# A decoder layer with routed experts: the shared network moved into the cross-attention tiles, padding written at fixed rows, expert groups written out

**Profiler page.** How to read it: one execution, slowest core, us unless ns; L and a number is a source line. 1 busy time by engine, 2 the same in 40 slices (tenths; PEclk the granted TensorE clock), 3 DMA queues, 4 the chain that set the end, 5 groups by cost and what they waited for, 6 DMA issues and landing times.

```text
span 847.6 us, 19554 instructions
## 1 busy us (share of the span) xinstructions
PE 713.8 (84%) x4625; PEld 484.0 (57%) x4626; DVE 521.6 (62%) x1723; ACT 248.3 (29%) x519; POOL 412.8 (49%) x540
## 2 busy tenths in 40 slices
PE   6946868678778778789979999999999999997585
PEld 3524545435565556635446666666666666665374
DVE  5534777668778877564226666666666666665265
ACT  1213444235454444220102222222222222222012
POOL 2300555412776777675305555555555555555200
PEclk9985888579888988699989999999999999999798
DMA  8961111000222223436428989999999999986485
GB/s 278 308 211 26 27 25 24 10 15 15 86 86 80 87 85 110 154 130 220 166 78 187 206 186 205 205 206 204 207 207 204 205 208 206 205 202 119 93 262 167
DMA packets 101813, 125.13 MB, mean 148 GB/s; under 512 B 14865, under 2 KB 80897, under 8 KB 101634
## 3 DMA queue, kind: packets, MB, share of 16 engines
q1 hardware_dynamic: 56162, 68.58, 24.5%
q0 software_dynamic: 25152, 35.14, 23.1%
q10 hardware_dynamic: 20448, 20.77, 9.4%
HBM read 71.60 MB, written 50.74 MB: 144 GB/s over the span
## 4 chain that ended last, share of the span: by engine, by line
PE 45%; POOL 15%; SPq 13%; issue 11%; DVE 9%; DMA 3%; DVEq 2%; ACT 1%; ACTq 0%; POOLq 0%
PE ps L877 16%; PE ps L896 12%; POOL rows_d L467 7%; PE ps L887 5%; POOL ltmp L105 4%; SPq L318 4%; PE ps L867 3%; POOL lrs L106 3%; SPq L364 3%; PE ps L932 3%; SPq L329 2%; SPq L365 2%; DVEq L1217 1%; PE ps L743 1%; PE ps L754 1%
## 5 line engine op out<-in xcount | busy, mean ns | idle before, releaser
L489 POOL DMA_INDIRECT acc_d<-reg_q,toks x132 | 205.1, 1554 | 165.6 <-DVE reg_q L1250 153.4
L877 PE MATMUL ps<-wring,reg_q 128*128 x528 | 181.7, 467 | 1.2 <-DVE reg_q L1220 1.2
L896 PE MATMUL ps<-wring,reg_q 88*128 x528 | 136.6, 380 | 0.6 <-ACT reg_q L607 0.6
L896 PEld LDWEIGHTS ps<-wring,reg_q 88*128 88x128 f32 x528 | 99.4, 191 | 38.0 <-issue 7.8
L467 POOL DMA_INDIRECT rows_d<-x_sb,slot x96 | 93.7, 976 | 38.0 <-issue 25.0
L877 PEld LDWEIGHTS ps<-wring,reg_q 128*128 128x128 f32 x528 | 91.6, 194 | 30.2 <-issue 2.9
L1220 DVE COPY reg_q<-ps 128x256 f32<-128x256 f32 x132 | 56.0, 425 | 62.8 <-PE ps L867 60.1
L607 ACT ACTIVATE reg_q<-ps 88x256 f32<-88x256 f32 x132 | 50.2, 380 | 151.6 <-PE ps L887 103.1
L1250 DVE TENSOR_SCALAR reg_q<-ps,wcol 128x256 f32<-128x256 f32 x132 | 63.8, 483 | 30.9 <-PE ps L896 29.7
L611 ACT ACTIVATE reg_q<-ps 128x176 f32<-128x176 f32 x132 | 41.9, 318 | 123.6 <-PE ps L877 123.6
L1230 DVE TENSOR_TENSOR reg_q<-reg_q,ps 128x176 f32<-128x176 f32 x132 | 44.6, 338 | 41.9 <-ACT reg_q L611 41.5
(11 more groups left out here) (182 smaller groups left out, 1092.6 us busy)
## 6 DMA issues: line engine op xcount, KB each, us to landing
wring<-in_wgu SPq DMA_DIRECT2D x64, 352.0 KB
reg_q<-rows_d ACTq DMA_DIRECT2D x134, 136.0 KB
wring<-in_wdn SPq DMA_DIRECT2D x64, 176.0 KB
acc_d<-pad SPq DMA_DIRECT2D x68, 128.0 KB
wring<-acc_d SPq DMA_DIRECT2D x16, 512.0 KB, 4.6
rows_d<-pad SPq DMA_DIRECT2D x33, 136.0 KB
rows_d<-pad POOLq DMA_DIRECT2D x32, 136.0 KB, 2.1
acc_d<-reg_q,toks POOLq DMA_INDIRECT x132, 4.7
```

What stands on the lines that cost most here:

```text
L489: g.indirect_dma_start(out=acc_d[:, :], out_offset=bass.IndirectOffsetOnAxis(ap=toks[:, q:q + 1], axis=0), in_=y_sb[:, q, :], in_offset=No ...
L877: last = mm(ps[:, 2 + r, 0:2 * F], xgT[:, r, c * P:(c + 1) * P], wring[:, bass.ds(w_slot * W_SLOT + c * 2 * F, 2 * F)], start=(c == 0), st ...
L896: last = mm(ps[:, 6 + r, 0:D], actT[0:FH, r, c * P:(c + 1) * P], wring[0:FH, bass.ds(slots[0] * W_SLOT + WGU + c * D, D)], start=(c == 0), ...
```

**Old kernel.**

| what | value |
|---|---|
| time, median of 3 runs | 850.93 us (849.38 to 851.45) |
| the profiled execution, its time and its span | 849.2 us, 847.6 us |
| self attention, first scores of a tile in the chain to the end | about 65 to 178 us |
| one issue of a diagonal copy (L329) to the next | 0.64 us |
| one issue of a zero block (L318) to the next | 0.49 us |
| cross attention | about 178 to 364 us |
| one tile of it, from one normalized tile (L1043) to the next | 11.28 us (270.77 to 282.06) |
| shared network and padding up to the first expert block | 364 to 434 us |
| table: last padding issue to the first expert transpose | 422.92 to 434.15 us |
| expert blocks | 434 to about 792 us |
| two expert blocks inside the loop, and across a turn of it | 5.21 us, 5.48 us |
| TensorE, VectorE, GpSimd, ScalarE busy | 713.8, 521.6, 412.8, 248.3 us |

**Task.**

```python
x = _layernorm(x + self_attention(x))     # 16 heads of 16, alibi bias, 30*tanh(s/30), causal
x = _layernorm(x + cross_attention(x, ctx))  # 32 heads of 8, 8 key/value heads, no weights
x = _layernorm(x + ffn(x))

def ffn(x):                               # x: 2048 x 256
    scores = softmax(x @ gate_w.T)        # 64 experts
    topk_w, topk_ids = top_k(scores, 6)   # weights divided by their sum
    # each token goes through 6 of 64 experts, each 256 -> 2*176 -> 256
    routed = sum over its experts e: topk_w * (silu(g_e) * u_e) @ w_down[e].T
    # and through one shared network, 256 -> 2*352 -> 256
    shared = (silu(sg) * su) @ ws_down.T
    return routed + shared
```

**Change tried.** Three of the four groups of the shared network are done within cross-attention tiles, one part (one third of a group's gate and up product, or its down product) in each tile, in two halves; for the banks, both halves of a tile's scores now use banks 0 and 1, and the shared network banks 2 and 3. ScalarE computes one Silu in such a tile. The fourth group stays behind the tiles. The padding of expert `e` goes to its first 128 rows, `e * REGION`, written in self attention with four issues ahead of the diagonal copies of each tile from the third on, and the scatter waits for them. An expert's last block no longer runs over its end: it starts at most 128 rows ahead of it, overlaps the block before, and the rows that it has twice get weight 0. The sure groups of expert blocks are written out instead of a loop.

```diff
         def groups(eng, last, step):
             sure = T * TOPK // P // XS - 1
-            with eng.Fori(0, sure // 2) as pair:
-                for h in range(2):
-                    step(pair * 2 + (1 + h))
+            for n in range(1, sure):
+                step(n)
...
+            def pad_rows(e):
+                sp.dma_start(rows_d[e * REGION:e * REGION + P, :], pad[:]).then_inc(pads, 16)
+
             for i in range(2, NT):
+                for e in range(4):
+                    pad_rows((i - 2) * 4 + e)
                 q_tile(i, i % 2)
+            for e in range((NT - 2) * 4, NE):
+                pad_rows(e)
...
-            with sp.Fori(0, NE // 2) as e:
-                at_row = sp.value_load(offi[0:1, bass.ds(e, 1)], min_val=0, max_val=PAD_ROW)
-                sp.dma_start(rows_d[bass.ds(at_row, P), :], pad[:]).then_inc(pads, 16)
...
+            def shared_gate(n, f):
+                m = SFC[f][1]
+                sc.wait_ge(sg_mm, n * 3 + (f + 1))
+                wait(sc, sh_in, n * 3 + f)
+                a.activation(sgate_m[0:m, :], ps[0:m, 2, :], ACT.Silu).then_inc(sg_act, 1)
...  (ScalarE, end of cross_step)
+                n, f = divmod(i - GROUP - 1, GROUP)
+                if 0 <= n < GM and f < 3:
+                    shared_gate(n, f)
...  (TensorE, scores)
-                if not (isinstance(i, int) and i == 0):
-                    pe.wait_ge(xs_sub, (i - 1) * KC + c + 1)
+                wait(pe, xs_sub, i * KC + c)
-                        last = mm(ps[t, 2 * c + g, :], x1T[half, r, c, t], xkeys[r][half, c, :, t],
+                        last = mm(ps[t, g, :], x1T[half, r, c, t], xkeys[r][half, c, :, t],
...
+            def shared_half(i, u):
+                n, f = divmod(i - GROUP - 1, GROUP)
+                if not 0 <= n < GM:
+                    return
+                if f < 3:
+                    if u == 0:
+                        pe.wait_ge(x2T_in, (n + 1) * GROUP)
+                        wait(pe, sh_in, n * 3 + f)
+                    if f == 0:
+                        wait(pe, sd_ev, n * GROUP - 1 + u)
+                    shared_up(n, f, u, 2)
+                else:
+                    for j in range(2 * u, 2 * u + 2):
+                        pe.wait_ge(sh_in, n * 3 + 3)
+                        if u:
+                            pe.wait_ge(sd_ev, n * GROUP + j - 1)
+                        shared_down(n, j, 2 + j % 2, shid_m)
...  (TensorE, cross_step: shared_half(i, 0) ahead of the second scores, shared_half(i, 1) ahead of values(i, r, 1))
...  (VectorE, cross_step)
+            def shared_product(n, f):
+                m = SFC[f][1]
+                wait(ve, sd_mm, n * GROUP)
+                ve.wait_ge(sg_act, n * 3 + (f + 1))
+                v.tensor_tensor(shid_m[0:m, f, :], sgate_m[0:m, :], ps[0:m, 3, :], ALU.mult).then_inc(sh_in, 1)
...  (VectorE, table: the last block's row is capped, and the rows that it has twice are kept as a count)
+                t.then(v.tensor_tensor(capc[:, c:c + 1], capc[:, c:c + 1], cols[:, 2 + c:3 + c], ALU.min))
+                t.then(v.tensor_tensor(cols[:, 8 + c:9 + c], cols[:, 2 + c:3 + c], capc[:, c:c + 1], ALU.subtract))
...  (VectorE, ahead of the blocks: no expert matches a row that is there twice)
+            v.tensor_scalar(dupb, dupb, bi[:, 0:1], None, ALU.is_le).then_inc(eb_in, 1)
+            v.scalar_tensor_tensor(ebc, ebc, 2.0, dupb, ALU.add, ALU.mult).then_inc(eb_in, 1)
+            v.tensor_scalar(ebc, ebc, -2.0, None, ALU.add).then_inc(eb_in, 1)
```

More of the change, by code:

```diff
@@ L119, in decoder @@
         acc_d = nc.dram_tensor("acc_d", [XS * (T + P), D], F32, kind="Internal").ap()
-        tab_d = nc.dram_tensor("tab_d", [8, P], F32, kind="Internal").ap()
+        tab_d = nc.dram_tensor("tab_d", [10, P], F32, kind="Internal").ap()
         tabi_d = nc.dram_tensor("tabi_d", [8, P], I32, kind="Internal").ap()
@@ L181, in decoder @@
         wsd_sb = sb("wsd_sb", [P, 3, D])
+        GM = NT // GROUP - 1
+        at_shared = 3 * TOPK * NE + D + 8 * NE
+        shid_m = reg_q[:, at_shared:at_shared + 3 * N512].rearrange("p (f n) -> p f n", f=3)
+        sgate_m = reg_q[:, at_shared + 3 * N512:at_shared + 4 * N512]
         sgate = prob[:, :, :].rearrange("p r n -> p (r n)")[:, 0:3 * N512].rearrange("p (f n) -> p f n", f=3)
@@ L208, in decoder @@
         pre = [pre0, pre1]
-        cols, ns = sb("cols", [P, 8]), sb("ns", [P, 2])
-        tcol, tcoli = x1r[0:8, 0, 0:P], x1r[0:8, 0, P:2 * P].bitcast(I32)
+        cols, ns, cape, capc = sb("cols", [P, 10]), sb("ns", [P, 2]), sb("cape", [P, NE]), sb("capc", [P, 2])
+        tcol, tcoli = x1r[0:10, 0, 0:P], x1r[0:8, 0, P:2 * P].bitcast(I32)
         tab = bias[0:1, :, :].rearrange("p h s -> p (h s)").bitcast(I32)
-        offi, endi = (x1r[0:1, 1, n * NE:(n + 1) * NE].bitcast(I32) for n in range(2))
-        ebc = carve(2 * P)
+        endi = x1r[0:1, 1, 0:NE].bitcast(I32)
+        ebc, dupb = carve(2 * P), carve(2 * P)
         meta = carve(XS * (ROW - D)).rearrange("p (r n) -> p r n", r=XS)
@@ L246, in decoder @@
         rk_mm, rb_steps, rk_free, slot_in, scat = sem("rk_mm"), sem("rb_steps"), sem("rk_free"), sem("slot_in"), sem("scat")
-        tb_cols, tb_t, tb_row, tb_d, tb_in, tb_off, pads, pool_pads = (
-            sem(n) for n in ("tb_cols", "tb_t", "tb_row", "tb_d", "tb_in", "tb_off", "pads", "pool_pads"))
+        tb_cols, tb_t, tb_row, tb_d, tb_in, tb_dup, eb_in, pads = (
+            sem(n) for n in ("tb_cols", "tb_t", "tb_row", "tb_d", "tb_in", "tb_dup", "eb_in", "pads"))
         sg_mm, sg_act, sh_in, sd_mm, sd_ev = sem("sg_mm"), sem("sg_act"), sem("sh_in"), sem("sd_mm"), sem("sd_ev")
@@ L257, in decoder @@
             sem(n) for n in ("f_pair", "f_sum", "f_steps", "f_aggr", "f_newton", "f_stat", "f_out"))
-        N_PADS = XS * (T + P) // P + 1 + NE // 2
+        N_PADS = XS * (T + P) // P + 1 + NE
         RA_N, RB_N, XN_N = 5, 3, 3
@@ L276, in groups @@
             sure = T * TOPK // P // XS - 1
-            assert sure % 2 == 1
-            with eng.Fori(0, sure // 2) as pair:
-                for h in range(2):
-                    step(pair * 2 + (1 + h))
+            for n in range(1, sure):
+                step(n)
             with eng.Fori(sure, NB // XS - 1) as n:
@@ L361, in _ @@
                 weights(e, e)
-            sp.wait_ge(tb_off, 1)
-            with sp.Fori(0, NE // 2) as e:
-                at_row = sp.value_load(offi[0:1, bass.ds(e, 1)], min_val=0, max_val=PAD_ROW)
-                sp.dma_start(rows_d[bass.ds(at_row, P), :], pad[:]).then_inc(pads, 16)
             sp.wait_ge(tb_row, 2)
@@ L372, in _ @@
             sp.dma_start(ebc, tab_d[0:2, :].rearrange("(o a) n -> o (a n)", o=1).to_broadcast([P, 2 * P])).then_inc(tb_in, 16)
+            sp.dma_start(dupb, tab_d[8:10, :].rearrange("(o a) n -> o (a n)", o=1).to_broadcast([P, 2 * P])).then_inc(tb_dup, 16)
             for e in range(WS - 1):
@@ L465, in step @@
                     pool.wait_ge(x2_done, j + 1)
+                    if j == 0:
+                        pool.wait_ge(pads, 16 * N_PADS)
                     for k in range(TOPK):
@@ L473, in _ @@
                 step(i)
[L476 to L482, removed]
             def add_block(n, q):
@@ L569, in cross_step @@
                     a.activation(texp[:], top[:, 2:8], ACT.Exp, bias=lnmax[:, 0:1], accum_out=tsum[:]).then_inc(lg_exp, 1)
+                n, f = divmod(i - GROUP - 1, GROUP)
+                if 0 <= n < GM and f < 3:
+                    shared_gate(n, f)
             tiles(sc, cross_step, 2, 2)
[L574 to L583, removed]
+            sc.wait_ge(xv_mm, KC * NT)
+            for f in range(3):
+                m = SFC[f][1]
+                sc.wait_ge(sg_mm, GM * 3 + (f + 1))
+                a.activation(sgate[0:m, f, :], ps[0:m, SBANK[f], :], ACT.Silu).then_inc(sg_act, 1)
             sc.wait_ge(tb_in, 32)
@@ L588, in _ @@
             sc.wait_ge(pads, 16 * N_PADS)
-            sc.wait_ge(pool_pads, 16 * (NE // 2))
             sc.wait_ge(sc_mm, NT)
@@ L758, in values, with shared_up, shared_down @@
                 last.then_inc(xv_mm, 1)
-            def shared_up(n, f):
+            def shared_up(n, f, u, bank):
                 f0, m = SFC[f]
[L763 to L768, removed]
+                for k in range(KC):
+                    last = mm(ps[0:m, bank + u, :], wsgu_sb[:, k, u * SF + f0:u * SF + f0 + m],
+                              x2T[:, k, n * N512:(n + 1) * N512], start=(k == 0), stop=(k == KC - 1))
+                if u == 1:
+                    last.then_inc(sg_mm, 1)
+            def shared_down(n, j, bank, hidden):
+                for f in range(3):
+                    m = SFC[f][1]
+                    last = mm(ps[:, bank, 0:D], hidden[0:m, f, j * P:(j + 1) * P], wsd_sb[0:m, f, :],
+                              start=(f == 0), stop=(f == 2))
+                last.then_inc(sd_mm, 1)
+            def shared_half(i, u):
[15 more added lines that the diff above has]
```

(117 more changed lines are left out.)

**Outcome.** The edit cost 4.6% of the run time.

The changed kernel takes 889.62 us (median of 4 runs, 883.61 to 895.51), the kernel before beside it 850.19 us. The ratio is 1.0462, with a 95% interval of 1.0389 to 1.0535: 39 us slower. The profiled execution of the changed kernel took 883.61 us, the lowest of the four, and its span is 881.1 us against 847.6 us.

A forecast was written before the change was run, and what follows sets the result against it. Bounds differ by stage: SyncE between cross attention and experts and, after the change, in self attention; GpSimd held the cross tile. 850.9 - 37 - 3 + 17 + 12 = 840 us, range 820 to 860.

The forecast's parts named there:

- The gain between cross attention and experts (37 us): Between cross-attention tiles and experts: the stretch is emptied, 64 us become about 27, 37 us less.
- The padding in self attention (17 us): Self attention: four padding issues make SyncE the limit, tile 5.9 to about 7.1 us, 17 us more over fourteen tiles.
- The interleaved cross tiles (12 us): Cross attention: shared work over twelve tiles stretches the tile from 11.28 to about 12.3 us, 12 us more.
- The prediction's strongest way to the other side: Cross attention: Silu alternating with Exp and one bank pair stretch twelve tiles over 14.5 us, 39 us more, 867 us; slower 0.21.
- The expert groups written out (3 us): Experts: writing out the groups saves the loss at each loop turn, about 0.27 us times 11, 3 us less.

**Why the prediction was wrong.**

Forecast were 840 us, from 850.9 - 37 - 3 + 17 + 12; the kernel takes 889.6 us. The side was wrong, and the step that failed is the price of the interleaving, 12 us where ten tiles alone cost 32 us. The padding was mis-sized as well, and the single pair of score banks was missing from the sum.

- **The gain between cross attention and experts (37 us).** Right. The first expert transpose now follows tile 15's normalized row after 37.9 us instead of 72.1 us, 34.2 us less. The 53 us of padding issues (370.12 to 423.41 us) are gone, and what stays is the table (19.6 us from the last rank matmul to its last copy) and its round trip.
- **The padding in self attention (17 us).** Right mechanism, mis-sized: 23.8 us. SyncE did become the limit, but the tile is 7.57 us, not 7.1 us, and it was 5.83 us. Four padding issues and eight copies take 7.2 us in an undisturbed tile; in five of the fourteen tiles one copy's issue takes 1.3 to 1.9 us instead of 0.59 us. Why it does is not settled. The padding added to the kernel before, with all else left as it was, cost 24.7 us.
- **The interleaved cross tiles (12 us).** This step failed: "I expect a tile of about 12.3 us" was a sum of each engine's busy time, and it left out the order in which the engines wait for each other. Ten tiles went from 114.3 to 146.3 us, 14.6 us each. TensorE and VectorE stand in a ring: the shared matmuls wait for a product that frees their banks, the product stands behind 2.5 us of softmax in VectorE's queue, and VectorE's turn begins only when TensorE's value matmuls end. With the product alone moved ahead of the softmax, ten tiles took 124.0 us and the kernel 866.4 us. What then remains, 9.7 us over ten tiles, is about what the prediction had for the whole. That is no confirmation of its sum of busy times: one pair of banks alone, with no shared work in the tiles, made the same ten tiles 7.3 us longer, and how the 9.7 us divide was not separated.
- **The cross tiles without interleaved work (nothing forecast).** 12.2 us more, which the sum lacked. The first tiles lost their second pair of score banks and got nothing in return. One pair of banks alone, put into the kernel before, made the same stretch 12.3 us longer and the kernel 14 to 20 us slower (869.4 us against 849.7 us by the medians, 14 us by the ratio of 1.0161). Some 6 of the 12 us go with a lower granted clock (0.70 against 0.86 in the first five tiles): with the product put first and the padding moved away from the copies, at a clock of 0.84, these five tiles were only 5.6 us longer than before.
- **The prediction's strongest way to the other side** named tiles of over 14.5 us and 867 us, from Silu alternating with Exp and from one pair of score banks. The tiles came out so, but mostly for a third reason, the order on VectorE. Of its two reasons only the banks can have a part; with Copy in place of Silu, which takes the table loads away, ten tiles took the same 146.3 us.
- **The expert groups written out (3 us).** The turn of the loop does cost less: eight blocks take 20.8 us instead of 21.05 us. Yet from the first expert transpose to the end of the span the two kernels need 413.2 us (after) and 413.4 us (before); where the 2.5 us went was not separated.

The main cause of the 39 us is thus two orders in queues, each in front of something that another engine waits for: padding issues ahead of the diagonal copies (24.7 us when put alone into the kernel before) and a softmax ahead of the shared product (23 us less, 866.4 us against 889.6 us, with the product put first). With the single pair of banks they outweigh the 34 us won ahead of the experts. With both orders undone and everything else of the change kept, the kernel takes 836.8 us, 1.5% faster than before (ratio 0.9854, 0.9808 to 0.9900). That this lies near the 840 us of the forecast does not confirm its sum: there the padding costs no time, where the forecast had 17 us, and the single pair of banks costs some, where it had none. Giving the second pair of banks back to the changed kernel was not tried.

**What to carry to other kernels.**

When work moves into a loop that another engine limits, busy shares say only whether there is room. What the tile becomes is read by following the new waits around the loop in each engine's program order: an instruction that frees a buffer for another engine belongs ahead of longer work that nobody waits for yet. A queue that issues transfers has a time budget per tile like any engine; 0.7 us of slack (5.1 us of issues in a tile of 5.8 us) do not hold four issues of 0.5 us, even if the transfers themselves are cheap.

**What the runs showed of the hardware.**

With the padding writes ahead of the copies, SyncE's issuing made up 88% of the chain of waits from 60 to 178 us. With the same 64 writes issued by GpSimd ahead of its first normalization and by SyncE behind the last diagonal copy, the loss was gone (cross attention began at 174.55 us instead of 199.28 us), although the DMA rate from 60 to 100 us was higher (136 against 76 GB/s). The Trainium skill's "Perfetto Trace Analysis", section "DMA Optimizations", says that where descriptor generation is the bottleneck, which shows as an issuing engine that looks busy with slices, balancing the transfers over the engines that can issue may help; here it did, though place and engine were changed together.

A slower queue also costs clock. With the padding ahead of the copies TensorE had longer waits in self attention, and its mean granted clock there fell from 0.73 to 0.53, so that a tile's scores show 1.98 or 1.99 us in 14 of 16 tiles, where 8 of 16 had shown 1.09 us before. With the padding away from the copies the clock was 0.73 again.

Clock moved the price of one arrangement too. In the second cross tile with one pair of score banks, the same 112 matmuls kept TensorE busy for 12.93 us at a granted clock of 0.50 (the tile took 13.30 us) and for 7.42 us at 1.00 (10.31 us), in two different kernels. Why the clock differed between them is not settled.

A change of ScalarE's table costs the load and nothing visible beyond it: in the changed kernel the load at 305.75 us takes 1.28 us, and the Silu starts at 307.05 us, 0.02 us after its end. The Trainium skill's "ScalarE: Activation LUTs", section "What ACT_TABLE_LOAD costs", has the same 1283 ns for the load, but 1380 ns more for a drain, about 2.66 us in all; the trace shows no such gap at this switch.
